# Last expert of a mixture-of-experts stage: down weights in two transfers, the product in column halves, scatter to banks of its own

### What is the reference?

```
x = x + xattn(layernorm(x), ctx, ...)          # ctx: 25088 x 512
x = x + attn(layernorm(x), ...)
x = x + ffn(layernorm(x), ...)
# ffn, E = 32, H = 512, I = 1024:
shared_out = silu(x @ shared_gate) * (x @ shared_up) @ shared_down
topk_ids = argmax(x @ gate_w);  xs = x * sigmoid(max(x @ gate_w))
routed_out = for each token: silu(xs @ G[e]) * (xs @ U[e]) @ Dn[e],  e = topk_ids
return shared_out + routed_out
```

### What was edited?

The last expert's down weights come in two transfers of 1 MB, each with one half of the inner dimension, and its last ring round is written out. Its down product goes by part and, inside a part, by column half, the halves into banks 3 and 2. Each column half is copied to dd on its own and scattered, in four products of 256 columns, into banks 6, 7, 0 and 1. VectorE adds the accumulators (banks 4 and 5, all experts but the last) to x ahead of the last down product's copies, and then the four pieces. The two stores go by column half. The number of keep_warm matmuls ahead of the last down product goes from 48 to 24, four stand between its parts, and the 20 behind it are gone. The loop for further tiles clears banks 4 and 5 first, and they are added to x at its end. New semaphores are left out here.

```
@@ -288,6 +288,16 @@
         def turns_at(p):
 
             return [i for i in range(3 * NSH) if i % NR == p]
+
+        side = [slice(h * D // 2, (h + 1) * D // 2) for h in range(2)]
+
+        def down_bank(h):
+
+            return 3 - h
+
+        def piece_bank(h, t):
+
+            return 6 + t if h == 0 else t
 
         def tile_view(p, k):
             return deep[p] if k == 2 else wide[p]
@@ -428,11 +438,21 @@
                     e_was, k_was = turns_at(p)[-1] // 3, turns_at(p)[-1] % 3
                     sp.wait_ge(tile_done[k_was], e_was + 1)
                     load_tile(NSH + odd, k, p)
-            with sp.Fori(NSH // RING + 1, E // RING) as g:
+            with sp.Fori(NSH // RING + 1, E // RING - 1) as g:
                 for odd in range(RING):
                     for k in range(3):
                         sp.wait_ge(tile_done[k], g * RING + odd - 1)
                         load_tile(g * RING + odd, k, ring_homes[odd][k])
+            for k in range(3):
+                sp.wait_ge(tile_done[k], E - 3)
+                load_tile(E - 2, k, ring_homes[0][k])
+            for k in range(2):
+                sp.wait_ge(tile_done[k], E - 2)
+                load_tile(E - 1, k, ring_homes[1][k])
+            sp.wait_ge(s["down_done"], E - 2)
+            last_down = flat(deep[ring_homes[1][2]])
+            sp.dma_start(last_down[:, 0:IC // 2 * D], expert_weights(E - 1)[2][:, 0:IC // 2 * D]).then_inc(s["last_loaded0"], 16)
+            sp.dma_start(last_down[:, IC // 2 * D:], expert_weights(E - 1)[2][:, IC // 2 * D:]).then_inc(s["last_loaded1"], 16)
 
 
             sp.wait_ge(s["overflow_known"], 1)
@@ -445,9 +465,9 @@
                     sp.dma_start(flat(wg_shared), g_w).then_inc(s["gsh_loaded"], 16)
                     sp.dma_start(flat(wu_shared), u_w).then_inc(s["ush_loaded"], 16)
                     sp.dma_start(flat(wd_shared), d_w).then_inc(s["dsh_loaded"], 16)
-            for t in range(QT):
-                sp.wait_ge(s["out_ready"], t + 1)
-                sp.dma_start(a["out"].rearrange("a (t p) d -> p (a t) d", p=P)[:, t, :], x[:, t, :]).then_inc(s["out_stored"], 16)
+            for h in range(2):
+                sp.wait_ge(s["out_ready"], h + 1)
+                sp.dma_start(a["out"].rearrange("a (t p) d -> p (a t) d", p=P)[:, :, side[h]], x[:, :, side[h]]).then_inc(s["out_stored"], 16)
             sp.wait_ge(s["out_stored"], 32)
 
 
@@ -907,6 +927,29 @@
                 else:
                     shared_down(i)
 
+            def last_down(n, down_w):
+
+                for part in range(2):
+                    pe.wait_ge(s["last_loaded1"] if part else s["last_loaded0"], 16)
+                    for h in range(2):
+                        for j in range(JG):
+                            m = part * JG + j
+                            last = mm(ps[j * SLOT:(j + 1) * SLOT, down_bank(h), 0:D // 2], hh_t[:, m, :], down_w[:, m, side[h]],
+                                      start=(part == 0), stop=(part == 1))
+                        if part == 1:
+                            last.then_inc(s["down_done"] if h else s["down_part"], 1)
+                    if part == 0:
+                        keep_warm(4, 6)
+                pe.wait_ge(s["scat_ready"], n + 1)
+                for h in range(2):
+                    if h == 0:
+                        pe.wait_ge(s["d_part"], 1)
+                    else:
+                        pe.wait_ge(s["d_ready"], n + 1)
+                    for t in range(QT):
+                        mm(ps[:, piece_bank(h, t), 0:D // 2], scat[:, t * P:(t + 1) * P], dd[:, side[h]], start=True, stop=True
+                           ).then_inc(s["piece_done"], 1)
+
             def expert(n, tiles, first=False, last_one=False, more=True, shared=()):
 
                 (gate_w, gate_sem, gate_count), (up_w, up_sem, up_count), (down_w, down_sem, down_count) = tiles
@@ -927,8 +970,11 @@
                 for kind, i in shared:
                     shared_part(kind, i)
                 if last_one:
-                    keep_warm(48, 6)
+                    keep_warm(24, 6)
                 pe.wait_ge(s["ht_ready"], n + 1)
+                if last_one:
+                    last_down(n, down_w)
+                    return
                 pe.wait_ge(down_sem, down_count)
                 for m in range(IC):
                     j = m % JG
@@ -943,8 +989,6 @@
                     for t in range(QT):
                         last = pe.transpose(ps[:, 0, t * P:(t + 1) * P], slot_rep[:, t, :], ident[:, :])
                     last.then_inc(s["slotrow_in_psum"], 1)
-                if last_one:
-                    keep_warm(20, 6)
                 pe.wait_ge(s["d_ready"], n + 1)
                 pe.wait_ge(s["scat_ready"], n + 1)
                 for t in range(QT):
@@ -976,6 +1020,7 @@
             pe.wait_ge(s["overflow_known"], 1)
             more = pe.value_load(eo_i[0:1, 7:8], min_val=0, max_val=OV)
             with pe.If(more > 0):
+                pe.wait_ge(s["cleared"], 1)
                 with pe.Fori(0, OV) as o:
                     gather(o + E)
                     expert(o + E, [(wg_shared, s["gsh_loaded"], o * 16 + 32), (wu_shared, s["ush_loaded"], o * 16 + 32),
@@ -1548,7 +1593,7 @@
                     last = dve.tensor_scalar(slot_rep[:, t, :], ones[:, :], s_first[:, t:t + 1], None, ALU.mult)
                 last.then_inc(s["slotrep_ready"], 1)
 
-            def expert(n, first=False, more=True, shared=()):
+            def expert(n, first=False, last_one=False, more=True, shared=()):
                 dve.wait_ge(s["silu_ready"], n + 1)
                 dve.wait_ge(s["up_done"], n + 1)
                 dve.tensor_tensor(hh[:, :], sg[:, :], ps[:, 1, 0:GW], ALU.mult).then_inc(s["h_ready"], 1)
@@ -1564,6 +1609,15 @@
                 for kind, i in shared:
                     if kind == "up":
                         shared_h(i)
+                if last_one:
+                    dve.wait_ge(s["scatter_done"], E - 1)
+                    for t in range(QT):
+                        step(dve.tensor_tensor(x[:, t, :], x[:, t, :], ps[:, 4 + t, :], ALU.add))
+                    dve.wait_ge(s["down_part"], 1)
+                    dve.tensor_copy(dd[:, side[0]], ps[:, down_bank(0), 0:D // 2]).then_inc(s["d_part"], 1)
+                    dve.wait_ge(s["down_done"], n + 1)
+                    dve.tensor_copy(dd[:, side[1]], ps[:, down_bank(1), 0:D // 2]).then_inc(s["d_ready"], 1)
+                    return
                 dve.wait_ge(s["down_done"], n + 1)
                 dve.tensor_copy(dd[:, :], ps[:, 3, :]).then_inc(s["d_ready"], 1)
                 if more:
@@ -1595,17 +1649,22 @@
                 for k in range(RING):
                     expert(i * RING + NSH + k)
             for k in range(RING):
-                expert(E - RING + k, more=(k < RING - 1))
+                expert(E - RING + k, last_one=(k == RING - 1), more=(k < RING - 1))
             more = dve.value_load(eo_i[0:1, 7:8], min_val=0, max_val=OV)
             with dve.If(more > 0):
+                dve.memset(ps[:, 4:6, :], 0.0).then_inc(s["cleared"], 1)
                 with dve.Fori(0, OV) as o:
                     select_more(o)
                     tokens_in(o + E)
                     expert(o + E, more=False)
-                dve.wait_ge(s["scatter_done"], E + OV)
-            dve.wait_ge(s["scatter_done"], E)
-            for t in range(QT):
-                dve.tensor_tensor(x[:, t, :], x[:, t, :], ps[:, 4 + t, :], ALU.add).then_inc(s["out_ready"], 1)
+                dve.wait_ge(s["scatter_done"], E - 1 + OV)
+                for t in range(QT):
+                    step(dve.tensor_tensor(x[:, t, :], x[:, t, :], ps[:, 4 + t, :], ALU.add))
+            for h in range(2):
+                for t in range(QT):
+                    dve.wait_ge(s["piece_done"], h * QT + t + 1)
+                    last = dve.tensor_tensor(x[:, t, side[h]], x[:, t, side[h]], ps[:, piece_bank(h, t), 0:D // 2], ALU.add)
+                last.then_inc(s["out_ready"], 1)
 
 
 # ---- launch: one core; layouts only ----
```

More of the change, by code:

```diff
@@ L251, in perceiver_layer @@
         xg_ready gate_done silu_ready up_done h_ready ht_ready down_done d_ready scat_ready
-        scatter_done overflow_known out_ready
+        scatter_done overflow_known out_ready last_loaded0 last_loaded1 down_part d_part piece_done cleared
         """.split()
```

### What does the profiler show before the change?

The page is one execution under the profiler, slowest core; times in us unless marked ns, Lnnn a source line. Parts: engine busy times, 40 slices in busy tenths (PEclk is TensorE's granted clock), DMA queues, the critical chain, the costliest instruction groups (busy, mean ns, idle before and its releaser), DMA issues.

```text
span 1178.8 us, 16821 instructions
## 1 busy us (share of the span) xinstructions
PE 1048.4 (89%) x6756; PEld 715.0 (61%) x6756; DVE 616.6 (52%) x972; ACT 372.8 (32%) x546; POOL 3.5 (0%) x20
## 2 busy tenths in 40 slices
PE   8999999999999999999999999999976666666666
PEld 7867877888888888888875846445432222222223
DVE  4457878878878878887864255322121111111112
ACT  2344545546545546545533253000000000000000
POOL 1000000000000000000000000000000000000000
PEclk9999999999999999999999999999998989988899
DMA  9447898978778778778749344999999999999996
GB/s 343 184 139 279 297 332 328 335 271 299 273 277 298 273 273 306 267 274 298 274 178 400 121 193 180 427 428 425 426 425 427 427 429 429 427 427 427 428 428 275
DMA packets 90723, 381.50 MB, mean 324 GB/s; under 512 B 5568, under 2 KB 5696, under 8 KB 73792
## 3 DMA queue, kind: packets, MB, share of 16 engines
q1 hardware_dynamic: 90688, 381.00, 83.3%
HBM read 355.29 MB, written 25.69 MB: 323 GB/s over the span
## 4 chain that ended last, share of the span: by engine, by line
DMA 47%; PE 29%; DVE 16%; SPq 3%; ACT 2%; issue 2%; DVEq 0%; ACTq 0%
DMA deep<-in_r_down 23%; DMA strips<-turned 11%; DMA pt<-strips 8%; DVE nat_lo L1213 4%; PE ps L935 4%; DVE pt_lo L1218 3%; DVE turned L1240 3%; SPq L338 3%; DMA wide<-in_r_up 3%; DVE st L1225 2%; ACT pt_hi L1004 2%; PE ps L521 2%; PE ps L924 2%; PE ps L951 1%; PE ps L918 1%
## 5 line engine op out<-in xcount | busy, mean ns | idle before, releaser
L535 PE MATMUL ps<-ctt_hi,q_hi 128*128 128x512 f32 x392 | 156.0, 398 | 0.0
L537 PE MATMUL ps<-ctt_hi,q_lo 128*128 128x512 f32 x392 | 155.0, 395 | 0.0
L536 PE MATMUL ps<-ctt_lo,q_hi 128*128 128x512 f32 x392 | 154.9, 395 | 0.0
L549 PE MATMUL ps<-nat_lo,pt_hi 128*128 128x512 f32 x368 | 146.0, 397 | 0.0
L548 PE MATMUL ps<-nat_hi,pt_hi 128*128 128x512 f32 x368 | 143.6, 390 | 2.1 <-DVE pt_lo L1218 2.0
L550 PE MATMUL ps<-nat_hi,pt_lo 128*128 128x512 f32 x368 | 145.1, 394 | 0.0
L1157 ACT ACTIVATE sg<-ps 128x256 f32<-128x256 f32 x32 | 12.3, 384 | 389.3 <-PE ps L918 389.3
L1554 DVE TENSOR_TENSOR hh<-sg,ps 128x256 f32<-128x256 f32 x32 | 13.5, 421 | 231.3 <-PE ps L924 231.3
L935 PE MATMUL ps<-deep,hh_t 128*32 128x512 f32 x512 | 76.9, 727 | 54.2 <-DMA deep<-in_r_down 54.2
L1208 DVE TENSOR_TENSOR ctt_lo<-ctt,ctt_hi 128x2048 fp32r<-128x2048 f32 x49 | 110.8, 2289 | 17.9 <-ACT ctt_hi L996 17.9
L1000 ACT ACTIVATE nat_hi<-nat 128x2048 fp32r<-128x2048 f32 x48 | 92.0, 1917 | 85.9 <-DMA nat<-in_ctx_rows 85.9
(11 more groups left out here) (274 smaller groups left out, 1255.8 us busy)
## 6 DMA issues: line engine op xcount, KB each, us to landing
wide<-in_r_gate SPq DMA_DIRECT2D x32, 2048.0 KB, 26.0
wide<-in_r_up SPq DMA_DIRECT2D x32, 2048.0 KB, 27.4
deep<-in_r_down SPq DMA_DIRECT2D x32, 2048.0 KB, 26.0
ctt<-in_ctx_t SPq DMA_DIRECT2D x49, 1024.0 KB, 8.0
nat<-in_ctx_rows SPq DMA_DIRECT2D x48, 1024.0 KB, 7.4
strips<-turned SPq DMA_DIRECT2D x96, 256.0 KB, 5.6
pt<-strips SPq DMA_DIRECT2D x24, 1024.0 KB, 4.8
w_gate<-in_w_g_t SPq DMA_DIRECT2D x2, 1024.0 KB, 14.0
```

The source lines that it names most:

```text
L535: mm(o, qh, ctt_hi[par][:, c, :], start=(c == 0), stop=False)
L536: mm(o, qh, ctt_lo[par][:, c, :], start=False, stop=False)
L537: last = mm(o, ql, ctt_hi[par][:, c, :], start=False, stop=(c == HC - 1))
L549: mm(o, p_hi[:, w, :], n_lo[:, t, :], start=False, stop=False)
```

### How long did it take before?

| what | value |
|---|---|
| median of 3 runs | 1179.99 us (1176.66 to 1182.32) |
| the profiled execution's own time | 1180.69 us |
| its span | 1178.8 us |
| mean granted TensorE clock | 0.975 |
| PE busy | 1048.4 us (89%) |
| DVE busy | 616.6 us (52%) |
| share of DMA in the chain that ended last | 47% |
| loads deep<-in_r_down | 32 of 2048 KB, median 26.0 us from issue to landing |

### What did the forecast say?

The last down weights' landing at 1169.56 us bounds the end; product, copy and hand-overs start the scatter at 1170.95, scatter, addition and 2.87 store give 1176.2 instead of 1178.8. Forecast 1177.5 us from 1179.99, range 1174.6 to 1180.4.

### Faster or slower?

Change in run time: -0.24%.

| what | before | changed |
|---|---|---|
| median of 19 runs | 1179.96 us | 1176.26 us |
| lowest to highest | 1176.66 to 1184.17 us | 1174.59 to 1182.74 us |
| span of the profiled execution | 1178.8 us | 1173.9 us |
| mean granted TensorE clock | 0.975 | 0.975 |

The ratio is 0.9976, with a 95% interval of 0.9967 to 0.9985. Of 1179.96 us that is 2.8 us less, between 1.8 and 3.9; the two medians themselves lie 3.7 us apart, inside that interval.

The account below looks back on a forecast made before the run.

Parts of the forecast that it names:

- The whole: Whole kernel: summed tail ends the span at 1176.2 instead of 1178.8 us, 2.6 us less; median forecast 1177.5 from 1179.99 us.
- The landing keeps its time: Last expert's down weights: bytes unchanged, so they still land at about 1169.56 us.
- Half of the product is done ahead of the landing: Last down product: half done on the first transfer, leaving 0.96 of 1.92 us behind the landing, first column half after 0.48.
- Copy, scatter and additions overlap by column halves: Behind the landing: copy 0.42, hand-overs 0.05 and 0.31, scatter 1.94 us to 1172.89; one addition follows, ending at 1173.35.
- The accumulators' addition fits in idle time: VectorE ahead of the landing: the accumulators' additions, 1.28 us, fit in its idle time.
- The count and branch on VectorE: Overflow count read and branch between VectorE's last copy and first piece's addition: at 1.5 us would halve the gain.
- The clock stays full: TensorE around the last landing: clock kept full, the first part's product standing in for warming products.
- The store: End of the span: 2.87 us from the last addition to the end, kept as before.
- The strongest way to a slower end: Last expert's tail: half loads land 3 us later and the branch takes 2 us, giving about 1182 us.

### Why was the prediction right, and which of its terms were off?

The main cause of the measured outcome is that the serial work behind the last landing got shorter. The kernel takes 2.8 us less (ratio 0.9976, interval 0.9967 to 0.9985, so 1.8 to 3.9 us), and the stretch from the first down matmul behind the landing to the end of the span went from 9.11 us to 6.46 us in one trace of the changed kernel, 2.65 us less. In another trace of it the stores were stretched, the stretch was 7.43 us, and 1.68 us less are left. Up to the end of the last addition both traces agree: 3.77 us instead of 6.24, 2.47 less. A kernel with the two loads but with product, copy and scatter at full width ended its last addition after 4.72 us. By its trace, 0.78 of the 1.52 us that it wins come from the half of the product made ahead of the landing, 0.59 from the first addition no longer waiting for the whole scatter, and 0.15 from the shorter hand-over from copy to scatter. The column halves win the other 0.95 us. In the traces nothing else moved: from a load issued in the attention part to that down matmul it is 510.08 us in the kernel before and 510.15 and 510.17 us in two traces of the changed one.

- **The whole.** 2.6 us less were added up and 2.5 forecast for the median; 2.8 were measured by the ratio, and 2.65 in the trace in which nothing stretched the stores. That the two are so close is partly luck: the last addition came 0.11 us later than summed and the store took 0.18 us less.
- **The landing keeps its time.** Right. The last load sets the start of the tail in both kernels. It took 26.25 us before and 25.97 us with the down weights in one transfer again; with two, the second half took 25.29 to 27.00 us in five traces, counted from its own issue, which comes 0.37 us behind that of the first.
- **Half of the product is done ahead of the landing.** Right in kind, 0.1 us too large. With the last down weights in one load and the rest as changed, the additions ended 4.62 us behind the first down matmul instead of 3.77, so the split is worth 0.85 us, where half of 1.92, 0.96, had been taken. What is left behind the landing took 1.07 us.
- **Copy, scatter and additions overlap by column halves.** The sum put the end of the last addition 3.66 us behind the first matmul; measured were 3.77. Two errors partly cancel: the first copy starts after 0.77 us, not 0.53, and the hand-over from copy to scatter took 0.16 us, not 0.31. The scatter's 1.97 and the copy's 0.42 were as forecast. With two loads but everything at full width the last addition ended after 4.72 us, so the column halves are worth 0.95 us. The kernel before had 6.24.
- **The accumulators' addition fits in idle time.** Right: it took 1.40 us (1.28 had been taken) and ended 0.24 us before the last part of the product began. Put behind the two copies, it moved the end of the last addition by 1.69 us. What lets VectorE add early is that the last scatter goes to other banks, so that the accumulators are complete by then. The Trainium skill's page "PSUM — Partial Sum Buffer", section "PSUM bank collisions raise a hardware error", has it that two engines must not be in one bank and 32-partition quadrant at once, whatever the bytes; by that, an addition from a bank whose other half TensorE is still filling would have to be held back. No run here shows it, and scatter pieces into the accumulators' own banks weren't tried.
- **The count and branch on VectorE.** Feared at 1.5 us, measured 0.72 us between the last copy and the first addition, and just hidden: the four additions still end 0.45 us behind the scatter (1169.79 and 1170.24 us), which is one addition of 0.42 and a hand-over. The room is small: in that trace the last two additions took 0.82 us together and the first two 0.75, so by this estimate the last one waited about 0.07 us for the scatter, and a branch longer by more than that would have moved the end.
- **The clock stays full.** Right: the granted clock was 1.00 (the higher level, 2.4 GHz) behind the landing, also in the kernel before with the 20 warming matmuls behind the product left out, where the scatter took 1.98 us. These 20 had cost 0.20 us, which the prediction did not count as a gain of its own.
- **The store.** 2.87 us from the last addition to the end were taken over from before. This is the term that the first trace contradicts (3.66 us). With the rest as changed, stores by token half took 2.69 us, which looked like a price of the 1 KB rows; but column stores took 2.69 us when the changed kernel was traced again and 2.74 us with the accumulators added late. Storing by column half so neither cost nor gained anything that these traces show. In the long cases (3.66, and 3.53 us with the down weights in one load) an instruction fetch ran beside the second store's issue, and that issue took 1.44 and 1.23 us instead of 0.4. The Trainium skill's page "DMA: Bandwidth & Descriptors", section "Anatomy of one DMA — SWDGE (gpsimd) path", puts the fixed part of a transfer at about 2.0 us, and its fit gives 256 KB about 2.6 us, an estimate. The trace agrees roughly: 256 KB took 2.3 us from issue to landing in the second trace of the changed kernel, 0.3 less, and here SyncE issues it.

The strongest way to a slower end that had been named, half loads that land 3 us late and a branch of 2 us, did not happen in either part: the landing stayed and the branch was hidden.

What stays open: how often the fetch falls into the stores (it did in one of two traces of the changed kernel; the 1.8 to 3.9 us of the whole times are too wide to tell), and whether the fewer warming matmuls ahead of the last down product add to the gain. In one trace of the kernel before without its 20 later ones, the 48 earlier ones held up the down product: TensorE stood idle for 2.88 us until the up weights came, the up product then took 3.26 us at a granted clock of 0.57 (mostly the lower level, 1.2 GHz), and the 48 ended at about 1165.4 us, while no DMA traffic is seen from 1164.0 to 1165.3 us. There the stretch from the load in the attention part to the down product was 510.96 us. In the trace of the kernel before it was 510.08, and TensorE did wait for the weights.

### What carries over to other kernels?

Where a kernel ends with a stream of weights, only the work behind the last landing counts; split the last load along the contracted dimension (the one over which the product sums) and the rest by output columns, so that product, copy, scatter and addition overlap, and do everything that doesn't need the last bytes ahead of them. Expect from it a part of the serial tail and no more: 2.65 us of 9.11 here, 0.2% of the kernel. Judge such a gain from a point in the trace that both kernels share, and from more than one trace, since whole executions differ by more than it.

### What did the runs show of the hardware that was not expected?

- An instruction fetch on a DMA queue seems able to stretch the end of a kernel: a fetch of 0.02 MB beside the second of two stores went with an issue of 1.44 us instead of 0.39 and 0.97 us more from the last addition to the end (3.66 against 2.69, same kernel). With two loads and everything at full width a fetch that began beside the first store's issue went with 0.61 us for the second one and a store of 2.71 us, so it matters where in the stores it falls. In the three traces in which a fetch ran into the second issue, that issue ended 0.37 to 0.40 us behind the fetch (fetch to 1171.31, issue to 1171.71 us in the first trace of the changed kernel; 1171.94 and 1172.33; 1172.75 and 1173.12), as if its usual 0.4 us began only then. Against that stand the first issues: in three traces a fetch overlapped one (by 0.11 us in the kernel before, 0.15 with stores by token half, 0.22 at full width), and each took its usual 0.35 us. That the fetch is the cause is inferred from when it happens; no run took it away.
- Two executions of the same code reached the same point of the attention part 5.2 us apart (654.43 and 659.61 us; whether on one chip is not known), while from there to the last down product all eight traces took 510.08 to 510.96 us. Most of the spread between these executions arises ahead of that point. That the stream of expert weights evens out what happens on the engines behind it is a guess from this, not shown.
